# Two attention layers: value steps issued in pairs, the sum step behind the second pair, projection pieces gathered

### What is the reference?

```python
x = _group_norm(hidden_states, gn_gamma, gn_beta)          # 32 groups
x = x.reshape(B, C, H * W).transpose(0, 2, 1)
q = x @ wq.T + bq
k = x @ wk.T + bk
v = x @ wv.T + bv                                          # 8 heads of 64
scores = jnp.einsum('bhid,bhjd->bhij', q * scale, k)
probs = jax.nn.softmax(scores, axis=-1)
ctx = jnp.einsum('bhij,bhjd->bhid', probs, v)
out = _layer_norm(ctx @ wo.T + bo, ln_gamma, ln_beta)
return out.transpose(0, 2, 1).reshape(B, C, H, W) + residual
```

### What does the change do?

Value steps of key tiles 0 to 5 are issued two at a time, after steps 6, 10 and 14, where before one was issued after each even step from 4 to 14. The sum step goes behind the pair after step 10, ahead of the projection pieces; before it was alone after step 9. At a unit's end both first pieces of the q projection come before the transposes of the maxima, and value steps 6 and 7 follow these together; before, value step 6 came after step 15, then a piece of q, the transposes, value step 7 and the second piece. VectorE's scaling of the context moves by one step.

```diff
+VALUES_AFTER = {6: (0, 1), 10: (2, 3), 14: (4, 5)}
-SUM_AFTER = 9
-SCALE_AFTER = ((10, 12, 15, 16), (16, 17, 18, 19), (10, 11, 12, 13), (0, 0, 0, 1))
+SUM_AFTER = 10
+SCALE_AFTER = ((11, 13, 15, 16), (16, 17, 18, 19), (10, 11, 12, 13), (0, 0, 0, 1))
...
                                 for m in max_steps_after(u, h):
                                     max_step(b, u + 1, m)
-                            if h >= 4 and h % 2 == 0:
-                                value_step(b, u, h // 2 - 2)
-                            if h == STEPS - 1:
-                                value_step(b, u, KT - 2)
+                            for jt in VALUES_AFTER.get(h, ()):
+                                value_step(b, u, jt)
+                            if h == SUM_AFTER and u > 0 and u != UNITS - 2:
+                                sum_step(b, u - 1)
                             if not last:
                                 if h < 2:
                                     q_tile(b, u + 1, (h + 2,))
...
-                            if h == SUM_AFTER and u > 0 and u != UNITS - 2:
-                                sum_step(b, u - 1)
                             if (u, h) == (4, 1):
                                 group_means(b + 1)
                             if (u, h) == (5, 1):
                                 group_vars(b + 1)
                         if u + 2 < UNITS:
-                            q_tile(b, u + 2, (0,))
+                            q_tile(b, u + 2, (0, 1))
                         if not last:
                             max_rows(b, u + 1)
-                        else:
+                        for jt in (KT - 2, KT - 1):
+                            value_step(b, u, jt)
+                        if u == UNITS - 2:
+                            sum_step(b, u - 1)
+                        if last:
                             out_step(b, 0)
-                        value_step(b, u, KT - 1)
-                        if u + 2 < UNITS:
-                            q_tile(b, u + 2, (1,))
-                        elif not last:
-                            sum_step(b, u - 1)
```

### What did one profiled run look like?

The page is one execution under the profiler, slowest core; times in us unless marked ns, Lnnn a source line. Parts: engine busy times, 40 slices in busy tenths (PEclk is TensorE's granted clock), DMA queues, the critical chain, the costliest instruction groups (busy, mean ns, idle before and its releaser), DMA issues.

```text
span 4675.7 us, 68565 instructions
## 1 busy us (share of the span) xinstructions
PE 4482.9 (96%) x17344; PEld 2461.3 (53%) x17344; DVE 3487.1 (75%) x5532; ACT 2297.6 (49%) x3681; POOL 2478.9 (53%) x1940
## 2 busy tenths in 40 slices
PE   7999999999999999999989999999999999999999
PEld 5555465554655546555455454555546555465554
DVE  6877878778777786777867678586786767768676
ACT  4545545455453554535545445353553535445354
POOL 4636636366363663636626546364663636646365
PEclk9999999999999999999989999999999999999999
DMA  2010010200101001020020100101001010110101
GB/s 74 19 60 28 21 58 19 60 28 21 58 19 60 28 24 55 19 60 28 26 93 23 53 31 28 51 24 62 28 26 53 19 60 28 44 35 26 60 23 50
DMA packets 126921, 184.10 MB, mean 39 GB/s; under 512 B 8848, under 2 KB 74512, under 8 KB 125968
## 3 DMA queue, kind: packets, MB, share of 16 engines
q1 hardware_dynamic: 126480, 179.00, 11.7%
HBM read 145.42 MB, written 33.55 MB: 38 GB/s over the span
## 4 chain that ended last, share of the span: by engine, by line
PE 74%; DVE 16%; issue 8%; ACT 1%; POOL 1%; DVEq 0%; DMA 0%; ACTq 0%; SPq 0%; POOLq 0%
PE acc_ps L500 13%; PE max_ps L528 10%; PE scores_ps L486 10%; PE k_ps L403 8%; PE scores_ps L488 7%; PE q_ps L403 7%; DVE half_max L850 6%; PE max_ps L465 5%; DVE inv_sum L879 4%; PE k_ps L448 4%; PE q_ps L448 3%; PE k_ps L512 2%; PE gen_ps L465 2%; DVE wqk L760 2%; PE gen_ps L474 2%
## 5 line engine op out<-in xcount | busy, mean ns | idle before, releaser
L1073 POOL TENSOR_TENSOR e_sum<-e_sum,e 128x512 f32<-128x512 f32 x1536 | 2064.1, 1369 | 215.0 <-ACT e L685 214.7
L685 ACT ACTIVATE e<-scores_ps 128x512 f32<-128x512 f32 x2048 | 1195.4, 596 | 1069.6 <-PE scores_ps L488 955.0
L1070 POOL TENSOR_TENSOR e_sum<-e 128x512 f32<-128x512 f32 x256 | 330.3, 1293 | 1644.7 <-ACT e L685 1644.7
L850 DVE TENSOR_REDUCE half_max<-max_ps 128x1 f32<-128x512 f32 x1408 | 948.4, 684 | 266.1 <-PE max_ps L465 230.3
L500 PE MATMUL acc_ps<-e,v 128*64 128x512 f32 x4096 | 1104.6, 618 | 0.0
L486 PE MATMUL scores_ps<-q_both,k_sets 128*128 128x512 f32 x2048 | 903.7, 441 | 54.9 <-ACT e L685 51.5
L488 PE MATMUL scores_ps<-q_low,k_sets 128*128 128x512 f32 x2048 | 803.9, 393 | 0.0
L486 PEld LDWEIGHTS scores_ps<-q_both,k_sets 128*128 128x128 f32 x2048 | 383.1, 187 | 786.6 <-ACT e L685 699.8
L465 PE MATMUL max_ps<-k_sets,q_both 128*128 128x512 f32 x1408 | 559.2, 397 | 24.8 <-issue 23.0
L879 DVE RECIPROCAL inv_sum<-k_ps 128x128 f32<-128x128 f32 x512 | 485.5, 948 | 21.2 <-PE k_ps L512 18.2
L674 ACT ACTIVATE q_low<-gen_ps 1x512 fp32r<-1x512 f32 x256 | 150.4, 588 | 668.9 <-PE gen_ps L474 665.8
(11 more groups left out here) (73 smaller groups left out, 4160.0 us busy)
## 6 DMA issues: line engine op xcount, KB each, us to landing
wqk_raw<-in_wqk SPq DMA_DIRECT2D x134, 256.0 KB, 2.6
x_in<-in_x SPq DMA_DIRECT2D x64, 512.0 KB, 3.4
x_in<-middle SPq DMA_DIRECT2D x64, 512.0 KB, 3.5
x_res<-in_x SPq DMA_DIRECT2D x64, 256.0 KB, 2.9
middle<-y_out SPq DMA_DIRECT2D x64, 256.0 KB, 2.4
x_res<-middle SPq DMA_DIRECT2D x64, 256.0 KB, 3.0
out<-y_out SPq DMA_DIRECT2D x64, 256.0 KB, 2.0
heads_out<-in_x SPq DMA_DIRECT2D x4, 512.0 KB, 7.0
```

The lines of the kernel that those rows point to most:

```text
L685: nc.scalar.activation(e[:, h % RING, :], scores_ps[:, h % 2, :], ACT.Exp).then_inc(exp_done.sem, 1)
L850: nc.vector.tensor_reduce(half_max[:, half, it, head:head + 1], max_banks[m % 3], AX_X, ALU.max, negate=True).then_inc(max_done.sem, 1)
L1070: nc.gpsimd.tensor_tensor(total, e[:, head, :], new, ALU.add).then_inc(sum_done.sem, 1)
L1073: nc.gpsimd.tensor_tensor(total, total, new, ALU.add).then_inc(sum_done.sem, 1)
```

### How fast was the old version?

| | |
|---|---|
| median time of three runs | 4679.96 us |
| span of the profiled execution | 4675.7 us |
| TensorE busy (17344 matmuls) | 4482.9 us, 96% |
| VectorE busy | 3487.1 us, 75% |
| GpSimd busy | 2478.9 us, 53% |
| ScalarE busy | 2297.6 us, 49% |
| mean granted TensorE clock | 0.995 |
| idle of TensorE ahead of score matmuls (line 486), for ScalarE's exponentials | 51.5 us |
| chain that ended last: TensorE, VectorE, issue | 74%, 16%, 8% |

### Faster or slower?

Slower: a run takes 10.1% more time than it did.

The changed kernel takes 5150.39 us (median of four runs, 5144.03 to 5156.68), against 4679.58 us for the kernel before in the same job: a ratio of 1.1005, with an interval of 1.0992 to 1.1018. It is 10% slower. The profiled execution's span is 5142.2 us, and the mean granted TensorE clock fell from 0.995 to 0.948.

The account below looks back on a forecast made before the run. TensorE, busy 96% of the span, sets the time; 207 us of saved visits, less added waiting, leaves 1.0 us for each of an image's first six units, about 95 us in all: 4585 us, range 4520 to 4635 us.

Parts of the forecast that it names:

- one visit to f32 costs 0.35 us beyond its work: TensorE's switches to f32 steps: 0.09 + 0.15 + 0.10 us each; 592 fewer visits, about 207 us of work removed.
- the 0.10 us behind a visit: First fp32r matmul behind an f32 value step: shows 0.50 us instead of 0.40, counted in each visit's cost.
- 0.4 to 0.8 us more waiting per unit: Unit's end, TensorE waiting for maxima at the transposes: the later sum step adds 0.4 to 0.8 us per unit.
- Little to win in the last two units: Last two units of an image: VectorE and the exponentials leave little gain, as four scores follow without a value step.
- The strongest way to slower: VectorE's chain behind the later sum stays as long: five middle units grow 0.8 us each, about 4740 us; slower: chance 0.05.

### Why was the prediction wrong?

The prediction was 4585 us, a gain of 95 us; the kernel became 471 us slower, 5150 us. The step that failed is the wait that it charged against the gain: it allowed 0.4 to 0.8 us more per unit, at the unit's end, and put nothing for the clock. The runs show 3.15 us ahead of the last maximum in five units of each image, and a lower clock behind it.

**The main cause.** In five units of each image, 80 in all, TensorE waits 3.15 us ahead of the unit's last maximum, and in 76 of them runs the value steps behind it slower than at full clock. VectorE causes the wait: it is idle for 2.65 us while TensorE does two value steps and then the sum step, and afterwards has a reciprocal, a multiply and a part of the weight split, 3.6 us, to do before it reads the next maximum; TensorE's three banks for maxima are full by then. With only the order turned within that group, the sum step first and VectorE's first scaling part one step earlier, the kernel took 4756.4 us, 394 us less than the change. In the profiled executions 366 us of this lie in the 80 units, 4.57 us each. The two parts measured apart give nearly the same: the wait shrank by 2.50 us, and the clock is worth 2.02 us. The second figure comes from filling the wait with 13 useless matmuls, with the last maximum as late as it was: the changed kernel became 191.7 us faster, 161 us of it in these units.

**The step "one visit to f32 costs 0.35 us beyond its work".** A visit is a change of TensorE from fp32r matmuls to plain f32 ones and back; the change saves five in a middle unit, 1.75 us by the estimate. For one pair the size was right: it takes 1.86 us from its start to the next matmul (1383.12 to 1384.98 in the trace of the change), against 2 x 1.01 us, and the steps into and out of f32 are paid once. But little came out as time. With the order turned, the middle units took 28.52 us each, against 28.72 us before (averages of 80). Their marked waits rose from 0.50 to 1.21 us: 0.65 us ahead of the last maximum and, on average, 0.34 us for exponentials and 0.22 us for VectorE's split of the keys, in place of 0.50 us at the transposes. So the rest of TensorE's time fell by only 0.9 us. One part did not come at all: from the first to the second matmul of a score step it is 0.28 us on average in both kernels, so the 0.10 us behind a visit was not saved.

**The step "0.4 to 0.8 us more waiting per unit", at the transposes.** It failed in place and in size. The wait at the transposes fell, from 64.4 to 21.4 us over the span, and the wait where maxima are produced grew from 1.4 to 292.7 us. The waiting moved forward in the unit. It did so also with the sum step moved alone (24.5 us at the transposes, 79.9 us ahead of the maxima), and with pairs and the sum step put back (21.4 and 92.6 us). The sum step came 19.4 us behind the unit's transposes instead of 16.9 us, where the prediction had put it 0.8 us later; some 0.9 us of this is value step 6, now behind the transposes. The prediction took VectorE's work in a unit as one sum with a deadline at the end, and did not follow which bank TensorE needs when. Taking the weight split's 1.75 us out from between the maxima cut the wait to 1.50 us and the time to 4883.7 us.

**No term for the clock.** The prediction counted work and waits at full clock. The change's stretch behind the wait shows 0.57; of the two levels of 1.2 and 2.4 GHz that is mostly the lower. The kernel before had a mean of 0.995, but its trace already showed the price in a few places: at an image's start, behind 2.85 us of idling, a matmul of 0.79 us where 0.39 us is usual, and a granted clock of 0.51 (column before DMA share and GB/s).

```profile
1204.22 0.79 PE L465 MATMUL max_ps<-k_sets,q_both 128*128 128x512 f32 x1 [2.85 <-issue]
...
1203.60:1207.10 3.50, 2.88 (x7) 2.33 (x8) 1.08 (x3) 0.00 (x0) 0.00 (x0) 0.51 0.63 164
```

The Trainium skill, page "TensorE: Matmul & The Clock Gate", section "HAM oscillation — how this bites in real kernels", describes a loop whose repeated waits for a DMA make TensorE start slow again each time. The trace agrees for waits on VectorE: behind 3.15 us of idling, a pair of value steps took 3.24 us on average instead of 1.94, and was slower in 76 of 80 units.

**"Little to win in the last two units".** The prediction put these at nothing, since four scores then follow one another with no value step between them. They lost, with the output behind them, 107 us over 16 images, and the first units 9 us. With the pairs and the gathered end kept and the sum step put back behind step 9, the kernel took 4778.7 us, 99.6 us more than before; the middle units lose 1 us of this and these last two units 98 us. Its waits for exponentials in the last two units are 86 us against 51.5 us, and those ahead of maxima in the seventh unit 25.5 us against none. The gathered end alone, on the kernel before, took 4733.8 us: the wait at the transposes rose from 64.4 to 121.4 us, and 51 us were lost in the last unit with the output behind it, but only 3 us in the seventh. So the loss in the seventh unit needs the pairs; how that of the last unit divides between pairs and end where both are there was not measured.

**The strongest way to slower** that the prediction named, a VectorE chain behind the later sum step that stays as long and moves the unit's end, had the right engine, the wrong wait and a seventh of the cost (64 us over the kernel before). The later sum step with single value steps gave 4713.5 us, 34 us more.

### What carries over to other kernels?

When work on the bounding engine is gathered into longer groups, draw what the engine that feeds on it does meanwhile: it idles through the group and then gets its items in a burst, and a ring of three banks does not cover a group of 2.7 us plus 3.6 us of other work queued between two reads. Within a group, issue first what gives the other engine something to do. A new wait of TensorE has to be priced with the slow matmuls that may follow it: here each 3.15 us of waiting cost 2.0 us more.

### What did the runs show of the hardware?

What followed a wait of TensorE differed, between runs and within one. Behind 1.50 us of idling (weight split later) the next pair of value steps took 1.94 us all 80 times. Behind 2.54 us, with transposes between (gathered end alone), it took 2.87 us in the image shown and 1.94 us in one of 16. Behind 3.15 us (the change) it took 3.68 us in the unit shown and 1.94 us in four of 80. Two shorter waits close together were followed by slow matmuls as well: in the change's seventh unit 1.18 us and then 1.06 us, with 1.0 us between them, by matmuls of 0.63 us, where 0.39 us is usual, in all 16 images. In the run with filler the same two waits were followed by slow matmuls in only two of 16.

Some of VectorE's operations stretch while GpSimd adds exponentials: the multiply of 128 x 128 took 1.01 us within a run of four GpSimd additions, and 0.29 us when GpSimd was idle, as here in the changed kernel; this made the burst longer. The reciprocal took 0.95 us either way.

```profile
1393.16 5.47 POOL L1071 TENSOR_TENSOR e_sum<-e_sum,e 128x512 f32<-128x512 f32 x4 [1.58 <-ACT e L683]
1404.87 1.27 POOL L1071 TENSOR_TENSOR e_sum<-e_sum,e 128x512 f32<-128x512 f32 x1 [6.24 <-ACT e L683]
```

```profile
1402.26 0.29 DVE L880 TENSOR_TENSOR heads_out<-heads_out,inv_sum 128x128 f32<-128x128 f32 x1
```

The Trainium skill, page "SBUF — State Buffer", section "Who interferes with whom", says that a VectorE instruction with two SBUF inputs contends with a GpSimd instruction that reads SBUF; these rows agree (1.01 us against 0.29 us), while the row maxima, which read from PSUM, kept 0.68 us throughout.
